# The head of a self-attention block: scan units of 1,024 columns, three projections first, x split before the first rounding

**Profile.** One profiled execution on the slowest core, in us unless ns is written; L12 is line 12 of the kernel. 1 busy time (PEld: TensorE's weight loads), 2 busy tenths in 40 slices (PEclk: granted clock), 3 DMA queues, 4 the chain that ended last, 5 costly groups with the idle time before them and its releaser, 6 DMA issues. The chain is left out here.

```text
span 2080.8 us, 40199 instructions
## 1 busy us (share of the span) xinstructions
PE 1940.4 (93%) x15232; PEld 1636.3 (79%) x15232; DVE 1590.0 (76%) x2167; ACT 1435.3 (69%) x2829; POOL 1196.1 (57%) x791
## 2 busy tenths in 40 slices
PE   4499999999999999999999999999999999989990
PEld 1179998999789888997899999987899997854440
DVE  2477777888887888888787788888887787647778
ACT  2467777777777777777777777777777778643326
POOL 0265555666765555567755556667666664167760
PEclk6589999999999999999999999999999999999995
DMA  3311111012211111012111110021111003224019
GB/s 101 103 38 49 58 59 38 30 30 69 91 47 57 58 38 38 31 60 71 49 53 54 58 38 30 31 81 61 31 30 31 30 29 119 107 98 165 0 40 363
DMA packets 58278, 133.55 MB, mean 64 GB/s; under 512 B 9328, under 2 KB 9328, under 8 KB 57584
## 3 DMA queue, kind: packets, MB, share of 16 engines
q1 hardware_dynamic: 58096, 131.10, 18.7%
HBM read 84.48 MB, written 33.62 MB: 57 GB/s over the span
## 5 line engine op out<-in xcount | busy, mean ns | idle before, releaser
L670 POOL CAST Ph<-P 128x1024 fp32r<-128x1024 f32 x480 | 689.6, 1438 | 585.5 <-ACT P L461 585.0
L471 ACT ACTIVATE sc<-sc,nb 128x512 f32<-128x512 f32 x1024 | 676.2, 660 | 412.8 <-DVE nb L546 412.4
L546 DVE TENSOR_REDUCE nb<-sc 128x1 f32<-128x512 f32 x1024 | 695.2, 684 | 318.0 <-PE sc L381 317.7
L389 PE MATMUL acct<-Ph,xh 64*128 64x512 f32 x2048 | 811.8, 396 | 0.0
L389 PE MATMUL accb<-Ph,xh 64*128 64x512 f32 x2048 | 809.1, 395 | 1.5 <-ACT tb L481 1.3
L389 PE MATMUL accb<-Ph,xl 64*128 64x512 f32 x2048 | 803.5, 392 | 0.0
L389 PE MATMUL acct<-Ph,xl 64*128 64x512 f32 x2048 | 798.0, 390 | 0.0
L556 DVE TENSOR_TENSOR Pl<-P,Ph 128x1024 fp32r<-128x1024 f32 x512 | 664.2, 1297 | 53.8 <-POOL Ph L670 27.1
L389 PE MATMUL acct<-Pl,xh 64*128 64x512 f32 x2048 | 637.6, 391 | 0.0
L389 PE MATMUL accb<-Pl,xh 64*128 64x512 f32 x2048 | 635.0, 389 | 1.5 <-DVE Pl L556 1.4
L461 ACT ACTIVATE P<-ee 128x1024 f32<-128x1024 f32 x512 | 525.5, 1026 | 61.9 <-PE ee L373 42.8
(11 more groups left out here) (105 smaller groups left out, 1370.1 us busy)
## 6 DMA issues: line engine op xcount, KB each, us to landing
wk<-xt SPq DMA_DIRECT2D x32, 512.0 KB, 4.1
xres<-x SPq DMA_DIRECT2D x32, 512.0 KB, 4.3
x<-xres SPq DMA_DIRECT2D x32, 512.0 KB, 2.8
R<-rd SPq DMA_DIRECT2D x32, 256.0 KB, 3.2
xn<-x SPq DMA_DIRECT2D x16, 512.0 KB, 11.9
xr<-x SPq DMA_DIRECT2D x16, 512.0 KB, 11.2
out<-xr SPq DMA_DIRECT2D x16, 512.0 KB, 4.0
An<-x SPq DMA_DIRECT2D x14, 512.0 KB, 5.8
```

The costliest lines, as they stand in the source:

```text
L389: return pe.matmul(to[:], w[rows, g * GM + k, c * 128:(c + 1) * 128], p[rows, s, k * QC:(k + 1) * QC], start=g == 0 and i == 0, stop=g == ...
L471: nc.scalar.activation(sc[v % 2][:], sc[v % 2][:], ACT.Exp, bias=nb[:, t % 2, w:w + 1], accum_out=bsum[:, t % 2, w:w + 1]).then_inc(bsum_d ...
L546: nc.vector.tensor_reduce(nb[:, t % 2, w:w + 1], sc[v % 2][:], AX.X, ALU.max, negate=True).then_inc(nmax_done, 1)
L670: nc.gpsimd.tensor_copy(Ph[:, e % RP, :], P[:, e % 2, :]).then_inc(ph_done, 1)
```

**Timings so far.**

| | us |
|---|---|
| median of three runs (2081.54 to 2087.14) | 2083.57 |
| the profiled execution: its time / its span | 2082.55 / 2080.8 |
| PE busy in the span (15,232 matmuls) | 1940.4 (93%) |
| PE busy from 0 to 100 us | 44.0 |
| PE busy from 100 to 140 / 140 to 200 us | 35.06 / 60.00 |
| PEclk, 30 to 52 / 140 to 200 us | 0.58 / 1.00 |
| one piece of x on POOL: cast (L661) / subtraction (L663) | 1.04 / 2.35 |
| POOL's first piece of x, start | 80.95 |

**Reference program.**

```python
def _L0_conv_ref(x, w1, b1):                       # x: (4, 256, 64, 64)
    B, C, H, W = x.shape
    N = H * W
    xf = x.reshape(B, C, N)
    f = jnp.einsum('kc,bcn->bkn', w1, xf) + b1[None, :, None]      # K = 16 rows
    energy = jnp.einsum('bkn,bkm->bnm', f, f)
    attention = jax.nn.softmax(energy, axis=-1)
    out = jnp.einsum('bcm,bnm->bcn', xf, attention)
    out = out.reshape(B, C, H, W)
    return x + out * 0.1
# then: a = binary_act(x); y = conv3x3(a, alpha * sign(weights));
#       x + (y - mean(y)) * rsqrt(var(y) + 1e-5) * gamma + beta
```

**Change tried.** The scratch banks of the scan become one tensor of 1,024 columns, and so do the two lower accumulators, which together with ee make three pairs of banks. While nothing but scans runs (22 steps, UH), a unit is 1,024 columns wide, and units go around the three pairs; after that they are as before, 512 columns in two banks, though numbered so that pairs of column blocks stay together (unit_at). Projections 0, 1 and 2 are issued before the first scan and projection 3 before the fifth wide one; pieces 6 and 7 of the input are loaded ahead of the copies into U and T; the copies into T for the scans and those for the energies have semaphores of their own; the loads of xt are interleaved with the copies, and GpSimd splits all eight pieces of xt before its first rounding (before: four). A small exponential at the start of ScalarE's program comes before its other work.

```diff
@@ attention(): PSUM
-        acc_b = [ps(f"accb_{c}", [128, QC]) for c in range(CT)]
+        accb = ps("accb", [128, CT * QC])
+        acc_b = [accb[:, c * QC:(c + 1) * QC] for c in range(CT)]
         ee = ps("ee", [128, GW])
-        sc = [ps(f"sc_{k}", [128, 512]) for k in range(2)]
+        scw = ps("scw", [128, GW])
+        sc = [scw[:, k * 512:(k + 1) * 512] for k in range(2)]
+        wide = [scw, ee, accb]
...
+        UH = LAG - 2
+        def unit_count(v):
+            return v + 1 - UH if v >= 2 * UH else v // 2 + 1
+        def unit_at(v):
+            t, w = divmod(v, SU)
+            pair, half = divmod(w, 2)
+            j, i = divmod(pair, QT)
+            return t, 2 * j + half, i
+        HEAD_F = {0: (0, 1, 2), 4: (3,)}
+        HEAD_HL = {0: (0, 1), 2: (2,), 4: (3,)}
@@ SyncE
-                for base in (S0, 0):
+                for base, landed_in in ((S0, ts_in), (0, te_in)):
                     for j in range(2):
                         at = (2 * k + j) * 512
                         sp.dma_start(T[b % 2][base:base + KS, at:at + 512].bitcast(F32),
-                                     hl[s % 2][j * S0:j * S0 + KS, :]).then_inc(t_in[s % 2], 16)
+                                     hl[s % 2][j * S0:j * S0 + KS, :]).then_inc(landed_in[s % 2], 16)
...
+            for s in range(XP, SL):
+                load_piece(s)
             scan_rows(0)
             f_rows(0)
-            for s in range(XP, SL):
-                load_piece(s)
             scan_rows(1)
             for s in range(1, FU):
                 f_rows(s)
-            for m in range(XB):
-                load_xt(m)
+                load_xt(s - 1)
             load_res(0)
...
-                    if t == -1 and g in (2, 4, 6, 8):
+                    if t == -1 and g in (2, 4, 6, 8, 10):
                         load_xt(XB + g // 2 - 1)
-                    if t == 0 and g == 4:
-                        load_xt(XG - 1)
@@ TensorE
+            def scan_wide(u):
+                t, j, i = unit_at(2 * u)
+                if u >= 3:
+                    pe.wait_ge(bsum_done, u - 2)
+                for k in range(2):
+                    mm = pe.matmul(wide[u % 3][:, k * 512:(k + 1) * 512],
+                                   U[t % 2][S0:S0 + KE, i * 128:(i + 1) * 128],
+                                   T[t // CH % 2][S0:S0 + KE, (j + k) * 512:(j + k + 1) * 512], start=True, stop=True)
+                mm.then_inc(s_done, 1)
...
-                if u < G and u % 4 == 0:
-                    if u >= 8:
-                        pe.wait_ge(fp_done, u // 4 - 1)
-                    project(u // 4, acc_t[u // 4 % 2])
+                for s in HEAD_F.get(u, ()):
+                    if s >= 2:
+                        pe.wait_ge(fp_done, s - 1)
+                    project(s, acc_t[s % 2])
                 if 0 <= e < NG:
                     if e > 0:
                         pe.wait_ge(p_done, e)
+                    else:
+                        pe.wait_ge(bsum_done, (UH - 2) // 3 * 3 + 2)
...
-                if u < NG:
+                if u < UH:
+                    scan_wide(u)
+                elif u < NG:
                     scan(2 * u)
@@ ScalarE (VectorE's block_max is called in the same manner)
+            act.wait_ge(fill_done, 1)
+            nc.scalar.activation(dd[:, 0:1], sr[:, 31:32], ACT.Exp)
...
-                if u < NG:
-                    block_sum(2 * u)
+                if u < UH:
+                    block_sum(2 * u, wide[u % 3][:])
+                elif u < NG:
+                    block_sum(2 * u, sc[0])
...
-                if u < NG:
-                    block_sum(2 * u + 1)
+                if UH <= u < NG:
+                    block_sum(2 * u + 1, sc[1])
@@ VectorE
-                if u < G and u % 4 == 0:
-                    split_f(u // 4)
+                for s in HEAD_HL.get(u, ()):
+                    split_f(s)
@@ GpSimd
+            nc.gpsimd.memset(nb[:], 1e30).then_inc(fill_done, 1)
+            nc.gpsimd.memset(bsum[:], 0.0).then_inc(fill_done, 1)
...
-            for m in range(4):
+            for m in range(XG):
                 lower_x(m)
             for t, g in steps:
...
-                if 0 <= e < 4:
-                    lower_x(4 + e)
```

More of the change, by code:

```diff
@@ L153, in attention @@
         hl_done = sem("hl_done")
-        t_in = [sem(f"t_in{k}") for k in range(2)]
+        ts_in = [sem(f"ts_in{k}") for k in range(2)]
+        te_in = [sem(f"te_in{k}") for k in range(2)]
         us_in = [sem(f"us_in{k}") for k in range(2)]
@@ L250, in scan_rows @@
                 else:
-                    sp.wait_ge(t_in[s % 2], 64 * (s // 2 + 1))
+                    sp.wait_ge(ts_in[s % 2], 32 * (s // 2 + 1))
                 if t >= 2:
-                    sp.wait_ge(s_done, SU * (t - 1))
+                    sp.wait_ge(s_done, unit_count(SU * (t - 1) - 1))
                     sp.wait_ge(ue_in[t % 2], 16 * (t // 2))
@@ L376, in scan @@
             def scan(v):
[L377 to L381, removed]
-                          T[t // CH % 2][S0:S0 + KE, j * 512:(j + 1) * 512], start=True, stop=True).then_inc(s_done, 1)
+                t, j, i = unit_at(v)
+                if v // 2 >= UH + 1:
+                    pe.wait_ge(bsum_done, unit_count(v - 2))
+                elif v % 2 == 0:
+                    pe.wait_ge(bsum_done, (UH - 1) // 3 * 3 + 1)
+                pe.matmul(sc[v % 2], U[t % 2][S0:S0 + KE, i * 128:(i + 1) * 128],
+                          T[t // CH % 2][S0:S0 + KE, j * 512:(j + 1) * 512], start=True, stop=True).then_inc(s_done, 1)
+            def scan_wide(u):
[7 more added lines that the diff above has]
+                mm.then_inc(s_done, 1)
             def attend(t, g, c, i, half):
@@ L388, in attend @@
                 to = (acc_t, acc_b)[half][c]
-                return pe.matmul(to[:], w[rows, g * GM + k, c * 128:(c + 1) * 128], p[rows, s, k * QC:(k + 1) * QC],
+                return pe.matmul(to[:, :], w[rows, g * GM + k, c * 128:(c + 1) * 128], p[rows, s, k * QC:(k + 1) * QC],
                                  start=g == 0 and i == 0, stop=g == G - 1 and i == 5)
@@ L403, in _ @@
                         pe.wait_ge(p_done, e)
+                    else:
+                        pe.wait_ge(bsum_done, (UH - 2) // 3 * 3 + 2)
+                    if e % (G * CH) == 0:
+                        for k in range(2):
+                            pe.wait_ge(te_in[k], 32 * (e // (G * CH) + 1) * FU // 2)
                     if held[0]:
@@ L413, in _ @@
                     if u < G and u % 4 == 0:
-                        pe.wait_ge(t_in[u // 4 % 2], 64 * (u // 8 + 1))
+                        pe.wait_ge(ts_in[u // 4 % 2], 32 * (u // 8 + 1))
                     elif u % (G * CH) == 0:
                         for k in range(2):
-                            pe.wait_ge(t_in[k], 64 * (u // (G * CH) + 1) * FU // 2)
+                            pe.wait_ge(ts_in[k], 32 * (u // (G * CH) + 1) * FU // 2)
                 if 0 <= e < NG:
                     energy(e, 0)
-                if u < NG:
+                if u < UH:
+                    scan_wide(u)
+                elif u < NG:
                     scan(2 * u)
@@ L436, in _ @@
                             pe.wait_ge(fp_done, FU)
+                            pe.wait_ge(bsum_done, (UH - 3) // 3 * 3 + 3)
                         for i in range(6):
@@ L447, in _ @@
                                 top.then_inc(av_done, 1)
-                    if c == 0 and u < NG:
+                    if c == 0 and UH <= u < NG:
                         scan(2 * u + 1)
@@ L466, in exps, with block_sum @@
                     nc.scalar.activation(Ph[:, e % RP, :], ee[:], ACT.Exp).then_inc(p_done, 1)
[L468 to L471, removed]
+            def block_sum(v, to):
+                t, j, i = unit_at(v)
+                w = j * QT + i
+                act.wait_ge(nmax_done, unit_count(v))
+                nc.scalar.activation(to, to, ACT.Exp, bias=nb[:, t % 2, w:w + 1],
                                      accum_out=bsum[:, t % 2, w:w + 1]).then_inc(bsum_done, 1)
@@ L493, in _ @@
                 e, u = n + 2, n + LAG
-                if u < G and u % 4 == 0:
-                    copy_f(u // 4, acc_t[u // 4 % 2])
+                for s in HEAD_F.get(u, ()):
+                    copy_f(s, acc_t[s % 2])
                 if g == 0 and t >= 1:
@@ L535, in split_f @@
                 if s >= 2:
-                    dve.wait_ge(t_in[s % 2], 64 * (s // 2))
+                    dve.wait_ge(ts_in[s % 2], 32 * (s // 2))
+                    dve.wait_ge(te_in[s % 2], 32 * (s // 2))
                 if s == 2:
@@ L541, in split_f, with block_max @@
                                                Fp[s % 2][rows, :], ALU.mult, ALU.add).then_inc(hl_done, 1)
[L543 to L546, removed]
+            def block_max(v, of):
+                t, j, i = unit_at(v)
+                w = j * QT + i
+                dve.wait_ge(s_done, unit_count(v))
```

(21 more changed lines are left out.)

**After the run.** Faster: a run takes 2.5% less time than it did.

| | before | after |
|---|---|---|
| median, us | 2082.56 (2081.38 to 2087.14, 4 runs) | 2031.36 (2028.28 to 2033.25, 4 runs) |
| profiled execution: time / span, us | 2082.55 / 2080.8 | 2029.97 / 2028.1 |
| first product starts, us | 108.32 | 62.02 |
| from there to the first copy of a finished accumulator, us | 58.46 | 51.97 |
| PE busy in that stretch, us | 55.46 | 51.97 |

The ratio of after to before is 0.9749, with a 95% interval of 0.9728 to 0.9769: faster, by about 51 us. The median of before is here that of four runs.

The account below looks back on a forecast made before the run. The prediction took TensorE as nearly always busy from the first product on and mostly waiting in the head; about 24 us from steps and 23 from waits, about 47 off 2083.6, gave 2036 us, 8 times in 10 between 2027 and 2048.

Parts of the forecast that it names:

- Waits for T: Head: of four waits totalling 31.8 us two vanish, the fourth projection's shrinks to about 3 us, the first ends earlier: about 23 us.
- The earlier first scan: Head: the first wait for T ends about 2.5 us earlier, at about 18.4 us instead of 20.94.
- The step: Head: with wide units over three pairs of banks a scan step costs about 1.3 us, not 2.39: 22 x 1.1 = 24 us saved.
- Row sums near 48 us, first product near 61: First block's maxima and row sums end near 48 us, not 95.77; the chain stays 12.5 us, so the first product starts near 61.
- the split of x: GpSimd in the head: eight pieces at 3.4 us from about 27 us, through at about 55, just before the first rounding.
- The change leaves that loop's work as it was.: From the first attention product onward: TensorE nearly always busy, the loop's work unchanged; no gain counted there.
- The way to a slower time: Loop: new unit order or divided waits cost each of 512 steps 0.12 us (61 us), giving about 2098 us; slower by over 0.3%: 0.02.

**Why the prediction was right, and which term it lacked.**

The kernel fell from 2082.56 to 2031.36 us because the head, in which TensorE waits for rows of T and for scratch banks, ends 46.30 us earlier (first product at 62.02 us, before at 108.32), and because the first block of products takes 6.49 us less. The forecast was 2036 us, 2027 to 2048; the direction and the mechanism were right, and the time lies 4.6 us below the forecast.

- **Waits for T** (the copies of the projections that the scans read). The prediction counted about 23 us: two of four waits gone, one cut to 3 us, and the first scan 2.5 us earlier, at about 18.4. Its own rows give less: the three later waits are 31.8 - 10.8 = 21.0 us, 7.0 each, so the terms are 14.0, 4.0 and 2.5, together 20.5. The runs gave more. With the old order of the projections alone put back, the row sums of the first block, which its products need, came 22.21 us later and the first product 24.74 us later. The first scan started at 18.01 us instead of 20.94, which is 2.93, and 2.75 of this were kept under the old order (18.19). The term counted only idle time. A projection between scans also costs its own time: it took 9.15 us from its start to the next scan, of which TensorE waited 5.47. In the new order only the fourth stands between scans, for 3.61 us and with no wait for T.
- **The earlier first scan.** In the timelines of the two kernels, 1.24 of the 2.93 us come from ScalarE's first copy of a projection (10.35 us instead of 11.59), which before stood behind a table load of 1.28 us. The other 1.69 lie between the issue of the copies into T and the scan (3.66 us instead of 5.35); the scan now waits for two copies and not for four. No run put back either alone.
- **The step.** The prediction took 1.3 us a step and 22 x 1.1 = 24 us off. A step took 1.26 us (three in 3.77). With the narrow units alone put back, the row sums came 20.49 us later and the first product 22.04 us later. The step was right, and its gain 2 to 4 us too large. With wide units over two pairs of banks instead of three, a step took 1.87 us and the first product started 10.97 us later. Whether units of 512 columns with more banks would have done as well, no run shows.
- **Row sums near 48 us, first product near 61.** The row sums were done at 51.34, but the chain from there took 10.68 us and not 12.55 as before, so that the first product started at 62.02. Of the delay 2.66 us are GpSimd's. The prediction judged the split of x only by whether it ends in time (it did, at 56.71, with the first rounding at 58.16). But it also held three small operations of VectorE, which took 1.95, 0.85 and 1.03 us, and 0.17, 0.19 and 0.16 with the split put back. The kernel before already had a sign of it: the first of the three took 0.78 us there, beside a subtraction of GpSimd. Of the 1.87 us that the chain is shorter, 1.00 is the copy of the row sums, which before stood behind other copies in SyncE's queue until 97.01. So it is in part luck that the first product came within about 1 us of the forecast: one term was late by 3.3 us, the next too long by 1.8.
- **"The change leaves that loop's work as it was."** This is the step that failed, and the reason for most of the miss. It is true of the loop as a whole but not of its first block: the same prediction moved four splits of x out of that block and put their worth there at nothing. Before, with a split between them, GpSimd's roundings stood 5.28 us apart, and in the changed kernel 3.27. TensorE idled 3.00 us, at a mean granted clock of 0.94; without the splits it did not idle, at 0.98, and the block took 51.97 instead of 58.46 us. With the splits put back there, and all else as changed, the block took 58.44 us, at a clock of 0.97.
- **The way to a slower time**, 0.12 us more in each of the 512 steps, did not come about: the first copies of a finished accumulator in the two kernels lie 52.79 us apart, and the two spans 52.7.

Put together: 24.74 for the order of the projections, 22.04 for the units and 2.75 for the earlier start, less 2.66 for the split, are 46.87 us, against 46.30 measured in the head. That they come so near is in part chance, since single reversals need not add: up to the row sums the same terms give 42.79 of 44.43 us. With 6.49 in the first block the measured gain of the profiled executions is 52.79 us at that point. In whole times the move of the split is worth little: with the split put back alone, the kernel took 2034.29 us (2032.61 to 2037.65) against 2031.36 (2028.28 to 2033.25).

The Trainium skill, SBUF — State Buffer, section "Who interferes with whom", says that a VectorE operation with two inputs in SBUF (beside a GpSimd operation that reads SBUF), and a cast or copy in a mode that uses both ports, contend with GpSimd for a shared pair of ports, and that the one blocks the other for a whole instruction, while a reduction never contends. The trace agrees: a cast of 4 elements took 1.95 us and ended with GpSimd's subtraction, and the maxima of 1,024 columns stayed at 1.18 to 1.23 us beside such subtractions. In which mode the cast ran, no view shows. The same holds in the loop, where the remainder (two inputs in SBUF) took 2.02 us beside GpSimd's cast of x and 1.22 without one.

**What to carry to other kernels.**

In a relay over scratch banks (matmul, maximum, exponential), divide the round trip of one buffer by the number of buffers, and compare with the slowest engine: here 3.77 us over three pairs gave 1.26 us a step. Maxima that had their input ready followed one another 1.13 us apart in the changed kernel (28.03, 29.16, 30.29), so by an estimate from these rows a fourth pair could bring at most 0.13 us a step; no run tried it. Work that only one engine can start, and that others then wait for through a DMA, is best issued together at the start: each projection cost 9.15 us when it stood between scans. Before moving work of GpSimd, look at what VectorE does beside it: moved out of the products' loop the split gave back 6.49 us, and took 2.66 where it then lay beside a chain of small operations.

**What the runs showed that was not expected.**

- An operation of VectorE on 4 elements a partition can last 1.95 us. Its length was that of the rest of GpSimd's instruction: 0.17 us with GpSimd idle.
- Two projections of the same eight matmuls took 1.94 and 3.68 us in one kernel. The second, issued right behind 3.52 us of matmuls, ran in a stretch with a granted clock of 1.00 (2.4 GHz); the fourth, behind scans with pauses between them, in one with 0.50 (1.2 GHz). So the second and the third projection, run behind the first, were cheaper than the 3.6 to 3.7 us apiece that the kernel before showed for them singly. The stretch of the first projection is also recorded at 1.00, which does not fit its 3.52 us; that stays open.
